# Pre-summing softmax exponentials on GpSimd in a fused four-layer attention kernel

### What is the reference?

```python
normed = hidden_states * jax.lax.rsqrt(var + EPS) * norm_w
q = split_heads(normed @ wq)              # 16 heads of 64
k = split_heads(key_value_states @ wk)    # 64 keys
v = split_heads(key_value_states @ wv)
scores = jnp.einsum('bhqd,bhkd->bhqk', q, k)
attn = jax.nn.softmax(scores.astype(jnp.float32), axis=-1)
ctx = jnp.einsum('bhqk,bhkd->bhqd', attn, v)
return hidden_states + ctx @ wo
...
x = _L0_xattn_ref(...); x = _L1_xattn_ref(...); x = _L2_xattn_ref(...); x = _L3_xattn_ref(...)
```

### What was edited?

GpSimd gets four new stages a turn, `add0_gt`. Each adds the upper 32 columns of every head of a tile to the lower 32 (128 x 512 results), and then the upper 16 of those to the lower 16 (128 x 256). VectorE's `sums0` now waits for that and sums 16 columns a head. Normalising is as it was: tile 0 on VectorE, tile 1 on GpSimd. The order of the stages is new in all three passes and on all engines, and so is the choice of stages with large PSUM regions.

```diff
--- before.py
+++ after.py
@@ -98,43 +98,42 @@
 
 ORDER = {
     "first": {
-        "tensor": ("ctxT xnT_0 fold_k_0 fold_k_1 wvT xnT_1 wvo_0 s0_0 wvo_1 s0_1 fold_v_0 l3_small_t fold_v_1 p0T_0 l1_wT o0_0 "
-                   "l3_b p0T_1 ctx1 q1_0 o0_1 s1_0 q1_1 s1_1 max1_0 l3_rep st1_0 max1_1 l3_full st1_1 l12_w pv1_0 pv1_1 at1_0 "
+        "tensor": ("ctxT xnT_0 fold_k_0 fold_k_1 xnT_1 wvT wvo_0 s0_0 wvo_1 s0_1 fold_v_1 fold_v_0 l1_wT l3_small_t p0T_0 ctx1 "
+                   "o0_0 q1_0 p0T_1 s1_0 o0_1 l3_b q1_1 max1_0 s1_1 l3_rep st1_0 max1_1 l3_full st1_1 l12_w pv1_0 pv1_1 at1_0 "
                    "at1_1 ctx3 ctxT+"),
-        "vector": ("xnT_0 fold_k_0 fold_k_1 squares xnT_1 s0_00 s0_01 s0_10 sums0_0 s0_11 bias_sums sums0_1 l3_small_t l1_wT mask "
-                   "o0_0 ctx1 o0_1 l3_b s1_0 s1_1 l3_rep max1_1 l12_w l3_full at1_0 at1_1 stats1 ctx3 xnT_0+"),
-        "scalar": ("ctxT squares fold_k_0 xT_0 fold_k_1 wvT wvo_0 xT_1 exp0_00 exp0_01 wvo_1 exp0_10 fold_v_0 fold_v_1 exp0_11 "
-                   "p0T_0 p0T_1 q1_0 q1_1 max1_0 st1_00 st1_01 squares+ st1_10 st1_11 pv1_0 pv1_1 ctxT+"),
-        "gpsimd": ("xn sums0_0 sums0_1 key_blocks1 stats1 xn+ key_blocks3 sums0_0+ sums0_1+"),
+        "vector": ("xnT_0 fold_k_0 fold_k_1 xnT_1 squares s0_00 s0_01 mask s0_10 s0_11 sums0_0 l1_wT sums0_1 l3_small_t o0_0 ctx1 "
+                   "s1_0 o0_1 l3_b s1_1 l3_rep max1_1 bias_sums l3_full l12_w at1_0 at1_1 stats1 ctx3"),
+        "scalar": ("ctxT xT_0 fold_k_0 fold_k_1 wvT squares xT_1 wvo_0 exp0_00 exp0_01 wvo_1 exp0_10 fold_v_1 fold_v_0 exp0_11 "
+                   "p0T_0 q1_0 p0T_1 q1_1 max1_0 st1_00 st1_01 st1_11 st1_10 pv1_0 pv1_1 squares+ ctxT+"),
+        "gpsimd": ("xn add0_00 add0_01 add0_10 sums0_0 add0_11 sums0_1 key_blocks1 stats1 xn+ key_blocks3"),
     },
     "loop": {
-        "tensor": ("xnT_0 fold_k_0 y1T_0 fold_k_1 y1T_1 h1_0 xnT_1 s0_0 f1_0 s0_1 s2_0 f3_1- h1_1 fold_v_0 fold_v_1 p2T_0 f1_1 "
-                   "ctx1 s2_1 o2_0 p0T_0 p2T_1 s3_0 o2_1 o0_0 p0T_1 max3_0 s3_1 o0_1 st3_0 max3_1 q1_0 st3_1 pv3_0 s1_0 pv3_1 "
-                   "at3_0 q1_1 at3_1 max1_0 s1_1 a3T_1 a3T_0 w3_1 st1_0 w3_0 max1_1 st1_1 ctx3 pv1_0 pv1_1 y3T_0 y3T_1 at1_0 ctxT+ "
-                   "h3_0 at1_1 h3_1 f3_0"),
-        "vector": ("squares y1T_0 fold_k_0 fold_k_1 xnT_1 y1T_1 s0_00 s0_01 f1_0 s0_10 s2_0 s0_11 rsum2_0 sums0_0 f1_1 ctx1 s2_1 "
-                   "f3_1- o2_0 rsum2_1 sums0_1 s3_0 o2_1 stats4- s3_1 mask o0_0 o0_1 max3_1 s1_0 at3_0 at3_1 s1_1 w3_1 w3_0 stats3 "
-                   "ctx3 y3T_0 at1_0 y3T_1 at1_1 stats1 f3_0 xnT_0+"),
-        "scalar": ("h3_1- norm1- y1T_0 fold_k_0 xT_0 fold_k_1 bias1_0 y1T_1 h1_0 bias1_1 xT_1 exp0_00 exp0_01 s2_0 exp0_10 h1_1 "
-                   "fold_v_0 fold_v_1 p2T_0 exp0_11 s2_1 p0T_0 p2T_1 p0T_1 max3_0 st3_00 st3_01 q1_0 st3_10 st3_11 pv3_0 pv3_1 "
-                   "q1_1 max1_0 a3T_1 a3T_0 norm4- st1_00 max1_1 st1_01 st1_10 st1_11 norm3 pv1_0 y3T_0 pv1_1 y3T_1 squares+ ctxT+ "
-                   "h3_0"),
-        "gpsimd": ("key_blocks1 norm4- stats3 norm3 stats1 xn+ key_blocks3 sums0_0+ sums0_1+ stats4"),
+        "tensor": ("fold_k_0 xnT_0 y1T_0 fold_k_1 xnT_1 y1T_1 h1_0 s0_0 f1_0 s0_1 s2_0 f3_1- h1_1 fold_v_1 fold_v_0 p2T_0 f1_1 "
+                   "o2_0 s2_1 p0T_0 ctx1 s3_0 p2T_1 o0_0 o2_1 p0T_1 max3_0 s3_1 o0_1 st3_0 max3_1 q1_0 st3_1 pv3_0 s1_0 q1_1 pv3_1 "
+                   "at3_0 at3_1 max1_0 s1_1 a3T_1 a3T_0 w3_1 st1_0 w3_0 max1_1 st1_1 ctx3 pv1_0 pv1_1 y3T_0 y3T_1 at1_0 ctxT+ h3_0 "
+                   "at1_1 h3_1 f3_0"),
+        "vector": ("xnT_0 fold_k_0 y1T_0 xnT_1 fold_k_1 y1T_1 squares mask s0_00 s0_01 f1_0 s0_10 s2_0 s0_11 f3_1- rsum2_0 sums0_0 "
+                   "f1_1 o2_0 s2_1 rsum2_1 ctx1 sums0_1 s3_0 o2_1 o0_0 s3_1 stats4- o0_1 max3_1 s1_0 at3_0 at3_1 s1_1 w3_1 w3_0 "
+                   "stats3 ctx3 y3T_0 at1_0 y3T_1 at1_1 stats1 f3_0"),
+        "scalar": ("norm1- fold_k_0 xT_0 y1T_0 fold_k_1 bias1_0 xT_1 y1T_1 h1_0 bias1_1 exp0_00 exp0_01 exp0_10 s2_0 h1_1 fold_v_1 "
+                   "fold_v_0 p2T_0 exp0_11 s2_1 p0T_0 p2T_1 p0T_1 max3_0 st3_00 q1_0 st3_01 st3_10 st3_11 pv3_0 q1_1 pv3_1 norm4- "
+                   "a3T_1 a3T_0 max1_0 st1_00 max1_1 st1_01 st1_10 st1_11 norm3 pv1_0 y3T_0 pv1_1 y3T_1 h3_0 ctxT+ h3_1 squares+"),
+        "gpsimd": ("add0_00 add0_01 add0_10 sums0_0 add0_11 key_blocks1 sums0_1 stats4- norm4- stats3 norm3 key_blocks3 stats1 xn+"),
     },
 ...
 ROOMY = {
-    "first": ("at1_0 ctx1 ctxT o0_1 pv1_0 pv1_1 xnT_0").split(),
-    "loop": ("ctx1 ctxT f1_1 f3_0 max1_0 o0_1 pv1_0 pv1_1 q1_1 s2_1 xnT_0 y3T_0 y3T_1").split(),
-    "last": ("a3T_1 at3_0 f1_1 p2T_1 s2_0 s2_1 w3_1 y1T_0 y3T_0 y3T_1").split(),
+    "first": ("at1_0 at1_1 ctx1 ctx3 ctxT o0_0 o0_1").split(),
+    "loop": ("ctxT max1_0 p2T_0 pv1_0 pv1_1 pv3_1 s2_1 y1T_0 y3T_0 y3T_1").split(),
+    "last": ("a3T_0 a3T_1 f3_0 f3_1 p2T_0 s2_1 w3_0 y1T_1 y3T_1").split(),
 }
 
 
@@ -143,7 +142,7 @@
 IDLE_PRODUCTS = (4, 4, 2, 10, 5, 1)
 IDLE = {"idle_%d" % n: [("idle", n, 0, "idle")] for n in range(len(IDLE_PRODUCTS))}
 
-FRONT_ITEMS = {*FRONT, *WEIGHTS, "xT_0", "xT_1", "squares", "bias_sums", "xn", "sums0_0", "sums0_1", "mask", "key_blocks1", "key_blocks3",
+FRONT_ITEMS = {*FRONT, *WEIGHTS, "xT_0", "xT_1", "squares", "bias_sums", "xn", "sums0_0", "sums0_1", "add0_00", "add0_01", "add0_10", "add0_11", "mask", "key_blocks1", "key_blocks3",
                "stats1", "norm1", "s0_00", "s0_01", "s0_10", "s0_11", "exp0_00", "exp0_01", "exp0_10", "exp0_11",
                "st1_00", "st1_01", "st1_10", "st1_11"}
 
@@ -327,6 +326,8 @@
         prob = early[:, 0:4096].rearrange("p (g t n) -> p g t n", g=G, t=TILES)
         spread_f = probT["1"][:, 0, 0:4, :].rearrange("p c q -> p (c q)").rearrange("p (h k) -> p h k", k=KL)
         sums = sb("sums", [P, G, TILES, HEADS])
+        halves = [early[:, 4096 + 512 * t:4608 + 512 * t].rearrange("p (h k) -> p h k", k=KL // 2) for t in TS]
+        quarters = sb("quarters", [P, G, TILES, HEADS, KL // 4])
         rsum = {l: sb("rsum" + l, [P, G, TILES, HEADS]) for l in "13"}
         rsum["0"] = rsum["1"]
         qT = {l: sb("qT" + l, [P, G, QL]) for l in "13"}
@@ -364,6 +365,7 @@
         nmax_ready = {l: sem("nmax_ready" + l) for l in "13"}
         exps_ready = sem("exps_ready")
         rsum_ready = sem("rsum_ready")
+        quarters_ready = sem("quarters_ready")
         norm_vec, norm_pool = sem("norm_vec"), sem("norm_pool")
         prob2_ready = sem("prob2_ready")
         nmax2_ready, exps2_ready = sem("nmax2_ready"), sem("exps2_ready")
@@ -505,6 +507,16 @@
                     pool.wait_ge(ms_ready, turn + 1)
                     pool.tensor_tensor(out=rs[:, turn % 2, :], in0=ms[:, :], in1=half_power[:, :], op=ALU.pow).then_inc(rs_ready, 1)
 
+                def add_quarters(g, t):
+
+                    pool.wait_ge(exps_ready, (turn * G + g) * TILES + t + 1)
+                    if turn > 0 or g > 0:
+                        pool.wait_ge(quarters_ready, (turn * G + g) * TILES + t - 1)
+                    pv, half = prob[:, g, t, :].rearrange("p (h k) -> p h k", k=KL), halves[t]
+                    link(pool.tensor_tensor(out=half, in0=pv[:, :, 0:KL // 2], in1=pv[:, :, KL // 2:KL], op=ALU.add))
+                    pool.tensor_tensor(out=quarters[:, g, t, :, :], in0=half[:, :, 0:KL // 4], in1=half[:, :, KL // 4:KL // 2],
+                                       op=ALU.add).then_inc(quarters_ready, 1)
+
                 def normalise(g):
                     pool.wait_ge(rsum_ready, (turn * G + g) * TILES + 2)
                     pool.tensor_tensor(out=prob[:, g, 1, :].rearrange("p (h k) -> p h k", k=KL),
@@ -541,7 +553,7 @@
                                        op=ALU.add).then_inc(y_bias_ready["3"], 1)
 
                 return {"xn": input_norm, "key_blocks3": lambda: key_blocks("3", turn), "key_blocks1": lambda: key_blocks("1", turn),
-                        **of_each("sums0", normalise), 
+                        **of_each("sums0", normalise), **{"add0_%d%d" % (g, t): (lambda g=g, t=t: add_quarters(g, t)) for g in SEQS for t in TS}, 
                         "stats1": lambda: power("1", turn + 1, 0, G - 1), "stats3": lambda: power("3", turn + 1, 0, G - 1), "stats4": lambda: power("4", turn + 1, 0, G - 1),
                         **of_each("stats3", lambda g: power("3", turn + 1 + g, g, g)), **of_each("stats4", last_power),
                         **of_each("norm3", gain_of_one),
@@ -859,9 +871,8 @@
 
                 def sums0(g):
                     for t in TS:
-                        dve.wait_ge(exps_ready, (turn * G + g) * TILES + t + 1)
-                        pv = prob[:, g, t, :].rearrange("p (h k) -> p h k", k=KL)
-                        link(dve.reduce_sum(sums[:, g, t, :], pv, axis=AX.X))
+                        dve.wait_ge(quarters_ready, (turn * G + g) * TILES + t + 1)
+                        link(dve.reduce_sum(sums[:, g, t, :], quarters[:, g, t, :, :], axis=AX.X))
```

### What did one profiled run look like?

How to read it: one execution, slowest core, us unless ns; L and a number is a source line. 1 busy time by engine, 2 the same in 40 slices (tenths; PEclk the granted TensorE clock), 3 DMA queues, 4 the chain that set the end, 5 groups by cost and what they waited for, 6 DMA issues and landing times.

```text
span 617.0 us, 12915 instructions
## 1 busy us (share of the span) xinstructions
PE 554.2 (90%) x5020; PEld 434.3 (70%) x5020; DVE 441.6 (72%) x1041; ACT 376.6 (61%) x720; POOL 147.2 (24%) x162
## 2 busy tenths in 40 slices
PE   2888989999999899989999899989999999988875
PEld 2757666868867687767867687868876787767544
DVE  4276579857795869857895869866995779766443
ACT  1443357547774787368774778367764878367543
POOL 5013020303122321314031421314031421313004
PEclk9788999999999999999999999999999999999999
DMA  7300000010000100001000100001000100000001
GB/s 229 67 1 27 1 2 1 1 28 3 0 2 1 45 1 2 2 1 45 1 0 2 45 1 1 1 2 45 1 2 2 44 1 2 1 18 2 1 1 35
DMA packets 18347, 10.21 MB, mean 17 GB/s; under 512 B 3440, under 2 KB 17648, under 8 KB 18288
## 3 DMA queue, kind: packets, MB, share of 16 engines
q1 hardware_dynamic: 18288, 9.39, 5.5%
HBM read 7.28 MB, written 2.10 MB: 15 GB/s over the span
## 4 chain that ended last, share of the span: by engine, by line
PE 60%; ACT 18%; DVE 15%; issue 4%; POOL 3%; DVEq 0%; POOLq 0%
PE ps_big L1244 13%; ACT probT L618 6%; PE ps_big L1322 5%; PE ps_small L1276 5%; PE ps_big L1276 5%; DVE nmax L829 5%; ACT pre L645 4%; PE ps_big L1228 3%; PE ps_big L1307 3%; PE ps_big L1211 3%; PE ps_big L1267 3%; PE ps_small L1384 2%; PE ps_small L1376 2%; PE ps_big L1376 2%; PE ps_big L1384 2%
## 5 line engine op out<-in xcount | busy, mean ns | idle before, releaser
L829 DVE TENSOR_REDUCE nmax<-ps_big 128x16 f32<-128x1024 f32 x96 | 114.2, 1218 | 47.1 <-PE ps_big L1307 37.6
L618 ACT ACTIVATE probT<-ps_big 128x1024 f32<-128x1024 f32 x64 | 62.8, 1021 | 52.8 <-PE ps_big L1326 52.8
L510 POOL TENSOR_TENSOR early<-early,rsum 128x1024 f32<-128x1024 f32 x16 | 44.0, 2752 | 186.5 <-DVE rsum L865 186.5
L573 ACT ACTIVATE probT<-ps_big 128x1024 f32<-128x1024 f32 x32 | 30.9, 1013 | 43.4 <-PE ps_big L1267 43.4
L518 POOL TENSOR_TENSOR rstd<-var,half_power 128x4 f32<-128x4 f32 (+1 forms) x24 | 23.7, 987 | 135.5 <-DVE var L889 135.5
L629 ACT ACTIVATE hT<-ps_big,cols 128x256 f32<-128x256 f32 x128 | 50.0, 475 | 7.9 <-PE ps_big L1244 7.6
L645 ACT ACTIVATE pre<-pre,shift,rstd 128x128 f32<-128x128 f32 x92 | 37.9, 485 | 12.2 <-POOL shift L519 12.2
L603 ACT ACTIVATE early<-early,rs 128x1024 f32<-128x1024 f32 x32 | 36.4, 1147 | 8.5 <-DVE early L844 8.3
L1244 PE MATMUL ps_big<-y_hi,up_hi 128*128 128x256 f32 x128 | 38.8, 303 | 1.5 <-DVE y_lo L925 1.5
L844 DVE TENSOR_TENSOR early<-ps_big,nmax 128x1024 f32<-128x1024 f32 x32 | 39.2, 1225 | 1.1
L1322 PE MATMUL ps_big<-qT,k_blocks 32*128 32x256 f32 x512 | 35.8, 394 | 3.8 <-ACT probT L618 3.4
(11 more groups left out here) (268 smaller groups left out, 1359.3 us busy)
## 6 DMA issues: line engine op xcount, KB each, us to landing
x_in<-x SPq DMA_DIRECT2D x8, 256.0 KB, 3.6
out<-pre SPq DMA_DIRECT2D x7, 256.0 KB, 3.0
early<-L_xattn_wk SPq DMA_DIRECT2D x1, 512.0 KB, 3.6
early<-L_xattn_wq SPq DMA_DIRECT2D x1, 512.0 KB, 4.4
early<-L_xattn_wv SPq DMA_DIRECT2D x1, 512.0 KB, 6.5
early<-L_xattn_wo SPq DMA_DIRECT2D x1, 512.0 KB, 7.9
c_in<-ctx SPq DMA_DIRECT2D x8, 64.0 KB, 2.7
m_in<-mask_Bx1x1xS_if SPq DMA_DIRECT2D x8, 64.0 KB, 3.4
```

Source lines behind the costliest of these rows:

```text
L510: pool.tensor_tensor(out=prob[:, g, 1, :].rearrange("p (h k) -> p h k", k=KL), in0=prob[:, g, 1, :].rearrange("p (h k) -> p h k", k=KL), i ...
L618: act.activation(probT[l][:, g, 4 * half:4 * half + 4, :], psum[b.region][:, :].rearrange("p (c q) -> p c q", q=QL), ACT.Exp, scale=scale) ...
L829: return dve.tensor_reduce(out=nmax[l][:, g, part * HEADS:(part + 1) * HEADS], in_=ps[:, :].rearrange("p (h k) -> p h k", k=KL), op=ALU.ma ...
```

### How fast was the old version?

| | before |
|---|---|
| time, median of 3 (lowest to highest) | 615.67 us (614.54 to 618.73) |
| the profiled execution's own time | 618.8 us |
| span of the profile | 617.0 us |
| PE busy | 554.2 us (90%) |
| DVE busy | 441.6 us (72%) |
| ACT busy | 376.6 us (61%) |
| POOL busy | 147.2 us (24%) |
| chain that ended last | PE 60%, ACT 18%, DVE 15%, issue 4%, POOL 3% |

### What did the forecast say?

The prediction took TensorE to bound the kernel where the change acts. It subtracted 2 us for the first pass and 2 us for the loop: 615.7 - 2 - 2 = 611.7 us, with a range from 605.5 to 617.5 us.

### What happened to the run time?

Run time stayed within half a per cent, down by 0.38%.

| | before | changed |
|---|---|---|
| time, median of 21 runs each | 617.23 us | 614.32 us |
| lowest to highest | 614.39 to 619.56 us | 612.85 to 617.16 us |
| ratio, 95% interval | | 0.9962 (0.9947 to 0.9976) |
| span of the profile | 617.0 us | 612.2 us |
| DVE busy | 441.6 us | 417.9 us |

The kernel became 0.38% faster, 2.3 us of 617.2. This is by the ratio, which agrees with the means of the runs (617.2 and 614.8 us); the two medians lie 2.9 us apart. The median of before over 21 runs lies 1.6 us above that of the three runs known ahead of the prediction.

A forecast was written before the change was run, and what follows sets the result against it.

The forecast's parts named there:

- TensorE bounds a steady pass, and VectorE's freed time is worth little there: Steady pass: TensorE busy 64.2 of 67.9 us, so at most 3.7 us a pass to gain; little of VectorE's 28 us counts.
- The costs of the pieces: Per-tile work: GpSimd adds 1.3 and 0.65 us, 62 us in all; VectorE's 256-column sum 0.3 us, 28 us freed.
- The first pass gains 2 us: First pass: transposes wait 3.2 us for the last subtraction of maxima; the new order puts it ahead of the sums, 2 us.
- The freed VectorE and the new order give the loop 0.3 us a pass, 2 us in all: Loop: freed VectorE and new order together were given 0.3 us a pass, 2 us.
- TensorE's steady wait for the second layer's maxima: Steady passes: TensorE's wait for maxima on VectorE, 3.0 us in 7, was put outside the relieved stretch.
- The way to slower: GpSimd's adds and 2.75 us normalising queue; the second tile's transposes wait 0.7 us a pass; the kernel ends at 621 us.

### Why was the prediction right in direction and wrong in size?

**The main cause.** The kernel became faster because GpSimd took sums off VectorE in the first of the eight turns. With the adds alone in the old order it took 614.48 us against 616.27 us (ratio 0.9964, 0.9948 to 0.9981), with the adds in the first turn only 614.69 against 616.33 (0.9976, 0.9954 to 0.9998); the full change has 0.9962. That the changed kernel's gain is the same one rests on this equality; its own profile shows a shorter loop as well (below). In the first pass there is no other turn's work to fill TensorE while VectorE works through maxima, subtractions and sums. Before, TensorE waited 3.2 us for a subtraction that stood behind two sums of 1.2 us each. With sums of 0.4 us the subtraction started 1.6 us earlier in a profile with the same clock up to this stage, and 0.8 us earlier with the adds alone, where GpSimd held up VectorE's product by 1.0 us.

From the first maximum to the second layer's first spread product it took 35.7 us in both old-order profiles without the adds (clock 0.94), 33.2, 33.6 and 33.6 us in three old-order profiles with them (clock 0.98 to 1.00) and 34.1 us in a fourth (clock 0.94): a gain of 1.6 us at the same clock, up to 2.5 us where the clock did not drop as well. From 46 to 50 us the clock was 0.77, 0.57 and 0.65 in the three profiles without the adds, and 1.00 in four of the five with them (0.73 in the fifth). That the shorter wait keeps the clock up is not shown: it fell after a wait of 1.5 us and did not after waits of 1.6 and 2.4 us.

**TensorE bounds a steady pass, and VectorE's freed time is worth little there.** Right in the old order. With the adds alone six passes took 412.30 us against 412.23, while VectorE worked 14.7 us less in them. In the new order the freed time is worth 0.9 us a pass: 69.4 us without the adds, 68.5 us with them.

**The costs of the pieces.** A 512-column add on GpSimd, forecast at 1.3 us, took 1.28 us, a 256-column one 0.74 us (forecast 0.65), all of them 64.4 us (forecast 62). The 256-column sum, estimated at 0.3 us by the share of columns, took 0.39 us, so VectorE got back 25.6 us, not 28. The Trainium skill (GPSIMD Engine Reference, 4.1 Engine selection) puts two-input elementwise work on GpSimd at about twice VectorE's time. The add agrees: 2.49 ns a column for 512 columns on GpSimd, 1.13 ns for VectorE's two-input 1024-column product (1161 ns), 2.2 times. The same 1024-column product took 1.90 us on GpSimd where VectorE did not hold it up, 1.6 times.

**The first pass gains 2 us.** The size was right, the reason was not, so the size was luck. I credited the new order, which puts the subtraction ahead of the sums. With the new order and no adds the stretch took 36.8 us (clock 0.93) against 35.7 us: TensorE no longer waited 3.2 us for the subtraction but 2.5 us for the normalised tile, which stands behind the same full sums. The adds without the new order gained 1.6 to 2.5 us.

**The freed VectorE and the new order give the loop 0.3 us a pass, 2 us in all.** This is the term of the sum that was mis-sized: by the measured times it is about nothing. In the profiles the loop did become shorter, by 0.24 us a pass in six passes and 0.7 us in the first. In the six passes that came from the order: it removed TensorE's steady wait for the second layer's maxima, 0.43 us a pass, which the forecast had put outside what the change relieves. But against the adds alone, whose ratio is 0.9964, the full change at 0.9962 is worth 0.0002 or 0.1 us, each interval being about 1 us wide to either side, so that the difference is known to about 1.4 us (an estimate). Part of the loop's gain is given back: 0.3 us in the first stage against the adds in the old order (33.91 against 33.58) and 0.2 us in the last pass (66.45 against 66.23). Where the rest went is not shown, because the start of each profile ran at another clock. The forecast was thus a gain of 4.0 us or 0.65%, and 0.38% or 2.3 us came; the forecast time was 2.6 us low, 1.6 us of which is the median of before, 617.2 us over 21 runs against 615.7 over three.

**What the forecast did not see.** It added the two parts as if they were independent. The new order without the adds made the kernel 0.92% slower (0.70 to 1.14%): two full sums ahead of the fourth layer's maxima kept a PSUM region, and TensorE waited 0.8 us a pass for it. So the adds are worth 0.36% in the old order and, by the two ratios 1.0092 and 0.9962, 1.3% in the new one. How the changed kernel's own gain splits into adds and order therefore depends on which of them is put in first.

**The way to slower.** GpSimd was feared to queue its adds and its normalising, at 0.7 us a pass. In the changed kernel TensorE waited 0.7 us for GpSimd's normalising once, in the first pass, and the list of the loop's waits has none; in the kernel with all adds in the old order the list of TensorE's waits has none for GpSimd.

### What carries over to other kernels?

Cut a software-pipelined kernel's profile into its filling pass, one steady pass and its end before costing a change: here, in the old order, a steady pass gave nothing for 2.5 us less of VectorE, and one stretch of the filling pass, 6% of the span, gave all that the adds brought. A static order and the cost of the work in it belong together: an order made for short sums lost 0.9% with long ones, so test each part alone before crediting it. An idle engine that is half as fast can still take work from one that stands in front of the bottleneck, as long as its results are ready before they are asked for and the two engines do not hold each other up: one add that started 0.18 us ahead of VectorE's product cost VectorE 1.0 us.

### What did the runs show of the hardware that I had not expected?

VectorE and GpSimd held each other up, in both directions. Before, VectorE's normalising product of one tile and GpSimd's of the other start 0.16 us apart, in every one of the 16 pairs, and GpSimd's takes 2.75 us. In the kernel with the adds and the context's keys and values moved behind the first transposes, one of them started beside no such product of VectorE and took 1.91 us, but the add before it, which started 0.22 us behind VectorE's product (42.49 us, 1.16 us long), took 2.05 us in place of 1.28:

```profile
42.71 2.05 POOL L517 TENSOR_TENSOR early<-early 128x512 f32<-128x512 f32 x1 [1.04 <-ACT early L616]
...
45.53 1.91 POOL L523 TENSOR_TENSOR early<-early,rsum 128x1024 f32<-128x1024 f32 x1
47.39 1.46 POOL L517 TENSOR_TENSOR early<-early 128x512 f32<-128x512 f32 x1
```

Four profiles have one product of 1.9 us on GpSimd, clear of VectorE's; their others took 2.75 us beside VectorE's. So some 0.85 us of the 2.75 us that stood for the cost of normalising on GpSimd is time in which it was held.

With the adds alone the order of the starts was the other way round: GpSimd's add (39.77 us, 1.26 us long) started 0.18 us ahead of VectorE's product, and the product was held:

```profile
39.95 2.16 DVE L878 TENSOR_TENSOR early<-early,rsum 128x1024 f32<-128x1024 f32 x1
```

It took 2.16 us in place of 1.16, and in the profile with the adds in the first turn only it took 2.16 us again. So with the adds alone the last subtraction of maxima came 0.8 us earlier than before, and not 1.6 us as where the product was not held. VectorE's scaling of a 128x512 weight was held too, in the kernel with the adds and the moved context, beside GpSimd's two instructions at 45.53 and 47.39 us above:

```profile
45.95 1.77 DVE L1018 TENSOR_SCALAR up_hi<-probT,cols 128x512 fp32r<-128x512 f32 x1
47.76 1.65 DVE L1019 SCALAR_TENSOR_TENSOR up_lo<-probT,cols,up_hi 128x512 fp32r<-128x512 f32 x1
```

The same two took 0.48 and 0.75 us in the kernel before, where GpSimd was idle. The Trainium skill (SBUF — State Buffer, SBUF: two separate sides) states that the port pair which the two engines share is "an **exclusive lock**, not a bandwidth split", and that whichever starts first holds it for its whole instruction. These rows agree: the one that started second lost 0.8 to 1.3 us. In the changed kernel GpSimd's adds start clear of VectorE's product, which took 1161 ns in the mean of 16, as before, and this scaling comes 20 us later, beside an idle GpSimd, and takes 0.48 us again.
